# A mixture-of-experts block on one core: at most two indexed stores in flight on GpSimd

## The chip, the cores and the metric

The kernel runs on one core of one Trainium2 chip. The metric is device time in microseconds (us). Before the change three runs took 433.10, 433.55 and 434.32 us (median 433.55); the profiled execution took 433.56 us and its span, from first to last recorded instruction, is 431.8 us.

## The reference, cut to what matters

The input x is 2 sequences of 1024 rows of 128 numbers, float32. One attention layer and one expert layer follow each other, each behind a layer norm, and each adds the layer norm of its result to x:

```
x = x + layernorm(attention(layernorm(x)))
x = x + layernorm(experts(layernorm(x)))

# attention: latent = x @ W_basis.T; causal softmax(latent @ latent.T / 8) weighs the values, then W_o
# experts, per row of its input:
scores = sigmoid(x @ gate_w.T)                  # 64 experts in 8 groups of 8
4 best groups; in them the 8 best experts; their scores / sum * 2.5 -> rw
routed = sum over experts e of rw[e] * (silu(x @ Wg[e].T) * (x @ Wu[e].T)) @ Wd[e].T   # inner size 88
shared = the same with one inner size of 176 and no weight
out    = routed + shared
```

## The kernel before

The 2048 rows are 16 tiles of 128 rows, or 4 quads of 4 tiles. The code is one instruction list per engine, written out by hand; engines wait for each other by semaphores, and each engine works strictly in its own order. The attention of all quads comes first. The expert layer then goes two ways.

Quads 2 and 3 (DENSE) go through all 64 experts: in 11 rounds of 8 steps TensorE multiplies every row with every expert's slice, and the routing weights, zero for experts not chosen, scale the hidden values (lines 1740 to 1742 and 1769).

Quads 0 and 1 (SPARSE, 8 tiles) compute the 8 chosen experts only. VectorE gives each of the 8 x 1024 pairs (row, expert) a slot in an HBM table `pair_x`, sorted by expert (`slots`, line 1337; all 8 tiles at once). `scatter` (line 728) on GpSimd copies the rows of `x2_rows` there: one indexed store per tile t and choice k, 64 in all, each 128 rows of 512 bytes. `scatter(n)` issues two, so there are 32 such pairs, "I0" to "I31" in GpSimd's order; all 8 stores of a tile t count on one semaphore `s_scat[t]`, 16 for each. In GpSimd's order stand: I0, M2 (`write_route` of quad 2), J3 (`mask_groups`), I1, M3 (`write_route` of quad 3), and then I2 to I31 with nothing between them.

The table is read back in a *burst* in the middle of the dense rounds, after round 4 (`burst`, line 1980). SyncE's queue, also in order, holds: the reloads of the dense weights (`reload`, line 620, one per 2 dense steps, each waiting for TensorE to be done with the buffer), three loads of late weights behind each (`gu_w`, `down_w`, line 610), and then, before the reload of weights number 27, eight waits for all stores of all eight tiles (line 634) and the first four loads of `pair_in` from `pair_x` (line 616). TensorE's burst begins with `turn_pairs(0)`, which waits for the first of these loads; the down steps of the last two dense steps stand behind it, and then 64 units of two tiles each (lines 1920, 1942, 1954, 1967), whose results SyncE stores to `pair_y` (line 651). When all are stored, GpSimd's `gather` (line 741, 64 indexed loads) fetches each row's 8 results, and ScalarE and VectorE add them up beside the remaining dense rounds.

Of the kernel before, what the change touches and what calls it, by code (L numbers as in the profile page):

```python
# [54 lines left out]
def build(nc, x, w_basis_t, w_v, b_v, w_o_t, b_o, gate_w_t, gate_bias, w_experts, w_shared_up,  # L55
# [21 lines left out]
    CHOSEN = TOP_GROUPS * GE // 4  # L77
# [17 lines left out]
    with ExitStack() as ctx:  # L95
# [8 lines left out]
        def sem(name):  # L104
            return ctx.enter_context(nc.semaphore(name))
# [220 lines left out]
        s_scat = [sem(f"pairs_scattered{t}") for t in range(ST)]  # L326
# [339 lines left out]
        def _(pool):  # L666
# [61 lines left out]
            def scatter(n):  # L728

                t, half = n // 4, n % 4  # L730
                if n == 0:
                    pool.wait_ge(s_fill, 16 * (PAIR_TILES // 8))
                    pool.wait_ge(s_xn2, len(SPARSE))
                if half == 0:
                    pool.wait_ge(s_slots, t + 1)
                for k in (2 * half, 2 * half + 1):
                    g.indirect_dma_start(  # L737
                        pair_x, bass.IndirectOffsetOnAxis(ap=slots[:, t, k:k + 1], axis=0),
                        x2_rows[:, t, :], None).then_inc(s_scat[t], 16)
# [108 lines left out]
            for what, q, _ in POOL_ORDER:  # L848
                if what in "SX":
                    inv_sqrt(NORMS.index((what, q)), buffer_of(what, q), what == "X")  # L850
                elif what == "D":
                    inv_sqrt_att(q)
                elif what == "B":
                    make_select()
                elif what == "K":
                    make_rank_constants()
                elif what == "I":
                    scatter(q)
                elif what == "P":
                    norm_x(q)  # L860
                elif what == "M":
                    write_route(q)
                elif what == "F":
                    add_bias(q)
                elif what == "J":
                    mask_groups(q)
                elif what == "L":

                    pool.wait_ge(s_shhi, q + 1)
                    n = WD if q == 0 else GATE_AT + REST  # L870
                    g.tensor_tensor(sh_lo[:, q, 0:n], sh_raw[:, q, 0:n], sh_hi[:, q, 0:n],
                                    ALU.subtract).then_inc(s_shlo, 1)
                elif what == "R":
                    split_lo(q)
                elif what == "E":
                    low_part(q)
# [1213 lines left out]
```

## Time and profile before

| | before |
|---|---|
| median of 3 runs | 433.55 us (433.10 to 434.32) |
| profiled execution | 433.56 us |
| its span | 431.8 us |
| TensorE busy | 390.5 us, 90% |
| VectorE busy | 289.1 us, 67% |
| ScalarE busy | 212.9 us, 49% |
| GpSimd busy | 184.6 us, 43% |
| mean granted TensorE clock | 0.971 |

A line of the profile tells start and duration in us from the start of the span, engine (PE is TensorE, DVE VectorE, ACT ScalarE, POOL GpSimd, SP SyncE), line number, operation and the names out<-in; in brackets the idle time of the engine ahead of it and what ended it. "DMA to landing" is the time from the start of the issuing instruction to the moment when the last of its 16 counts has arrived. The granted clock is 1.00 at TensorE's full 2.4 GHz and 0.50 at 1.2 GHz.

### The profile page before, as it was taken

To read this page: it belongs to the slowest core of one execution; us is meant where nothing else is said; L and a number is where in the kernel's file an instruction comes from. 1 tells how busy PE (TensorE), PEld (TensorE's weight loads), DVE (VectorE), ACT (ScalarE), POOL (GpSimd) and SP (SyncE) were. 2 spreads that over 40 slices of the span, in tenths; PEclk is the share of its full clock that TensorE was granted. 3 is DMA by queue.
4 is the path that set the end of the run, shared out by engine and by line. 5 is a ranking of instruction groups with operands and counts; after the bars stand their busy time and mean duration, and the time that the engine had idled before them with its cause. 6 is when DMAs were issued, how large, how long until landed. Compare 5 with 4: busy or idle time off the path is not lost.

```text
span 431.8 us, 7312 instructions
## 1 busy us (share of the span) xinstructions
PE 390.5 (90%) x2023; PEld 297.7 (69%) x2024; DVE 289.1 (67%) x761; ACT 212.9 (49%) x557; POOL 184.6 (43%) x242
## 2 busy tenths in 40 slices
PE   6889996959999999996999999999997999999994
PEld 4779883535566666663899999999665556556563
DVE  6665987655475766672466666654667888888884
ACT  4568885213333333331566666665353444545424
POOL 7683645446777777300000000000577767676001
PEclk9999999666999999998999999999999999999999
DMA  6359300000159987614466566663232222332001
GB/s 174 125 222 403 157 2 1 2 24 31 49 187 305 291 218 202 163 38 134 128 173 183 168 178 185 169 171 101 83 88 85 80 79 80 93 108 63 9 6 49
DMA packets 65467, 54.03 MB, mean 125 GB/s; under 512 B 7013, under 2 KB 61333, under 8 KB 65429
## 3 DMA queue, kind: packets, MB, share of 16 engines
q1 hardware_dynamic: 60469, 44.85, 34.4%
q0 software_dynamic: 4096, 8.40, 6.3%
q10 hardware_dynamic: 864, 0.33, 0.3%
q8 instruction: 18, 0.29, 0.3%
q14 instruction: 20, 0.16, 0.1%
HBM read 31.53 MB, written 22.02 MB: 124 GB/s over the span
## 4 chain that ended last, share of the span: by engine, by line
PE 62%; DVE 12%; POOL 10%; ACT 7%; issue 6%; DMA 2%; POOLq 0%; SPq 0%; DVEq 0%; ACTq 0%
PE ps L1769 12%; PE ps L1942 9%; PE ps L1740 7%; PE ps L1742 7%; PE ps L1741 7%; PE ps L1967 7%; ACT picked L1088 4%; POOL picked L746 4%; PE ps L1920 4%; PE ps L1954 3%; PE ps L1692 2%; POOL xn L807 2%; DVE hid L1311 2%; DVE up_w L1301 2%; DVE picked L1415 1%
## 5 line engine op out<-in xcount | busy, mean ns | idle before, releaser
L746 POOL DMA_INDIRECT picked<-pair_y,slots x64 | 62.7, 980 | 147.2 <-DMA pair_y<-pair_out 128.7
L997 ACT ACTIVATE ps<-ps 128x512 f32<-128x512 f32 (+1 forms) x92 | 51.8, 564 | 114.5 <-PE ps L1742 114.3
L1740 PE MATMUL ps<-x_hi,w_hi 128*128 128x512 f32 (+1 forms) x184 | 98.8, 537 | 10.0 <-DVE hid L1311 8.9
L1769 PE MATMUL ps<-hid,w_raw 128*128 128x512 f32 (+1 forms) x182 | 90.8, 581 | 0.6 <-DVE hid L1311 0.6
L1301 DVE TENSOR_TENSOR up_w<-ps,route_w 128x512 f32<-128x512 f32 (+1 forms) x92 | 61.1, 664 | 39.8 <-PE ps L1742 37.9
L737 POOL DMA_INDIRECT pair_x<-x_rows,slots x64 | 62.5, 977 | 21.0 <-issue 18.9
L1742 PE MATMUL ps<-x_hi,w_lo 128*128 128x512 f32 (+1 forms) x184 | 71.2, 387 | 0.0
L1741 PE MATMUL ps<-x_lo,w_hi 128*128 128x512 f32 (+1 forms) x184 | 70.7, 384 | 0.0
L1311 DVE TENSOR_TENSOR hid<-ps,up_w 128x512 f32<-128x512 f32 (+1 forms) x92 | 61.5, 668 | 7.4 <-ACT ps L997 3.5
L1740 PEld LDWEIGHTS ps<-x_hi,w_hi 128*128 128x128 f32 x184 | 34.8, 189 | 41.7 <-issue 28.0
L1394 DVE COPY pair_ht<-ps 88x256 f32<-88x256 f32 x64 | 26.9, 420 | 37.5 <-PE ps L1954 30.7
L1942 PE MATMUL ps<-gu_w,pair_xt 128*128 x256 | 49.5, 316 | 0.0
L1741 PEld LDWEIGHTS ps<-x_lo,w_hi 128*128 128x128 f32 x184 | 35.0, 190 | 19.2 <-issue 15.0
L1742 PEld LDWEIGHTS ps<-x_hi,w_lo 128*128 128x128 f32 x184 | 34.8, 189 | 7.4
L1769 PEld LDWEIGHTS ps<-hid,w_raw 128*128 128x128 f32 x182 | 34.0, 191 | 8.3 <-issue 1.0
L1967 PE MATMUL ps<-down_w,pair_ht 88*128 x256 | 39.2, 275 | 0.1
L1942 PEld LDWEIGHTS ps<-gu_w,pair_xt 128*128 128x128 f32 x256 | 38.3, 190 | 1.1 <-issue 0.5
L1028 ACT COPY pair_out<-ps 128x256 f32<-128x256 f32 x64 | 23.9, 373 | 22.8 <-PE ps L1967 22.8
L1967 PEld LDWEIGHTS ps<-down_w,pair_ht 88*128 88x128 f32 x256 | 33.6, 191 | 0.3 <-issue 0.3
L1920 PE MATMUL ps<-ident,pair_in 128*128 128x128 f32 x128 | 25.2, 278 | 4.2 <-DMA pair_in<-pair_x 3.8
L1021 ACT ACTIVATE pair_g<-ps 128x176 f32<-128x176 f32 x64 | 20.3, 318 | 14.7 <-PE ps L1942 14.7
L1012 ACT COPY pair_xt<-ps 128x256 f32<-128x256 f32 x64 | 24.1, 377 | 6.3 <-PE ps L1920 6.3
(220 smaller groups left out, 583.7 us busy)
## 6 DMA issues: line engine op xcount, KB each, us to landing
w_raw<-in_w_experts SPq DMA_DIRECT2D x44, 192.0 KB, 2.5
pair_x<-zero SPq DMA_DIRECT2D x16, 512.0 KB, 5.6
pair_in<-pair_x SPq DMA_DIRECT2D x32, 256.0 KB, 2.9
pair_y<-pair_out SPq DMA_DIRECT2D x64, 128.0 KB, 2.1
gu_w<-in_w_experts SPq DMA_DIRECT2D x22, 256.0 KB
down_w<-in_w_experts SPq DMA_DIRECT2D x16, 176.0 KB
pair_x<-x_rows,slots POOLq DMA_INDIRECT x64, 3.5
picked<-pair_y,slots POOLq DMA_INDIRECT x64, 2.5
```

What stands on the lines that cost most here:

```text
L737: g.indirect_dma_start(pair_x, bass.IndirectOffsetOnAxis(ap=slots[:, t, k:k + 1], axis=0), x2_rows[:, t, :], None).then_inc(s_scat[t], 16)
L746: g.indirect_dma_start(picked[:, t % 3, k, :], None, pair_y, bass.IndirectOffsetOnAxis(ap=slots[:, t, k:k + 1], axis=0)).then_inc(s_pick[t ...
L997: a.activation(bank, bank, ACT.Silu).then_inc(s_gated, 1)
L1301: v.tensor_tensor(up_w[:, k % 2, 0:w], ps[:, gate_bank(k) + 1, 0:w], route_w[:, group, 512 * dense_at(q) + lo:512 * dense_at(q) + lo + w], ...
L1311: v.tensor_tensor(hid[:, s % DEEP, 0:w], ps[:, gate_bank(k), 0:w], up_w[:, k % 2, 0:w], ALU.mult).then_inc(s_hid, 1)
L1740: t_.matmul(out_, hi, mhi, start=start, stop=False)
L1741: t_.matmul(out_, hi, mlo, start=False, stop=False)
L1742: return t_.matmul(out_, lo, mhi, start=False, stop=stop)
L1769: t_.matmul(ps[:, acc_bank(q) if lo == 0 else 6, 0:w], weights_[0:n, WD:WD + P], hid[0:n, s % DEEP, 0:w], start=start, stop=stop).then_inc ...
L1920: mm = t_.transpose(ps[:, 4, P * t:P * t + P], pair_in[:, g % 4, 2 * (u % 2) + t, :], ident[:])
L1942: mm = t_.matmul(ps[:, 2 + u % 2, 256 * t:256 * t + 2 * HID], pair_xt[:, u % 2, P * t:P * t + P], own[:, :, :, 0:PACK], start=True, stop=True)
L1967: mm = t_.matmul(ps[:, pair_bank(u), P * t:P * t + P], pair_ht[:, u % 2, P * t:P * t + P], rows[:, bass.ds(at[t], C)], start=True, stop=True)
```

## The change

GpSimd's `scatter` gets a wait ahead of each pair of stores. Ahead of pair `half` of tile t (half 1, 2, 3) it waits until the tile's 2, 4 or 6 earlier stores have landed; ahead of the first pair of tiles 1 to 7 it waits until all 8 stores of the tile before have landed. So at most two stores are in flight, and behind each second one the engine waits for both. Nothing else is changed: 64 stores of the same rows to the same slots, in the same order.

```diff
                 if half == 0:
                     pool.wait_ge(s_slots, t + 1)
+                    if t >= 1:
+                        pool.wait_ge(s_scat[t - 1], 16 * CHOSEN)
+                else:
+                    pool.wait_ge(s_scat[t], 16 * 2 * half)
                 for k in (2 * half, 2 * half + 1):
                     g.indirect_dma_start(
                         pair_x, bass.IndirectOffsetOnAxis(ap=slots[:, t, k:k + 1], axis=0),
```

No instruction changes its place on any engine. On GpSimd, from the first store on, the order before is this (the stores' semaphore for tile t is `pairs_scattered` with the tile's number; `slots_ready` is VectorE's):

```order
L737 DMA pair_x<-x_rows,slots 16384x128 [waits slots_ready,xn2_ready,pairs_cleared]
L737 DMA pair_x<-x_rows,slots 16384x128
L822 TENSOR_TENSOR route<-left,winv 128x512 [waits weight_sum_inverted]
L843 TENSOR_TENSOR masked<-choice,group_in 128x256 [waits route_ready,groups_chosen]
L737 DMA pair_x<-x_rows,slots 16384x128 x2
L822 TENSOR_TENSOR route<-left,winv 128x512 [waits route_t_psum,weight_sum_inverted]
L737 DMA pair_x<-x_rows,slots 16384x128 x4
L737 DMA pair_x<-x_rows,slots 16384x128 [waits slots_ready]
L737 DMA pair_x<-x_rows,slots 16384x128 x7
```

The same place after the change, where every line number is higher by 4:

```order
L741 DMA pair_x<-x_rows,slots 16384x128 [waits slots_ready,xn2_ready,pairs_cleared]
L741 DMA pair_x<-x_rows,slots 16384x128
L826 TENSOR_TENSOR route<-left,winv 128x512 [waits weight_sum_inverted]
L847 TENSOR_TENSOR masked<-choice,group_in 128x256 [waits route_ready,groups_chosen]
L741 DMA pair_x<-x_rows,slots 16384x128 [waits pairs_scattered0]
L741 DMA pair_x<-x_rows,slots 16384x128
L826 TENSOR_TENSOR route<-left,winv 128x512 [waits route_t_psum,weight_sum_inverted]
L741 DMA pair_x<-x_rows,slots 16384x128 [waits pairs_scattered0]
L741 DMA pair_x<-x_rows,slots 16384x128
L741 DMA pair_x<-x_rows,slots 16384x128 [waits pairs_scattered0]
L741 DMA pair_x<-x_rows,slots 16384x128
L741 DMA pair_x<-x_rows,slots 16384x128 [waits pairs_scattered0,slots_ready]
```

Every second store now carries a wait for stores; 31 of the 32 pairs have one, and the first pair of tiles 1 to 7 waits for two semaphores.

## Rows read from the trace of the kernel before

**Rows 1.** The page, part 4: the chain that ended last, shares of the span.

```profile
PE 62%; DVE 12%; POOL 10%; ACT 7%; issue 6%; DMA 2%; POOLq 0%; SPq 0%; DVEq 0%; ACTq 0%
```

**Rows 2.** Busy time by stretch: us, then PE, PEld, DVE, ACT, POOL, PEclk, DMA share, GB/s.

```profile
100.00:121.00 21.00, 19.16 (x61) 12.40 (x62) 9.45 (x15) 7.70 (x15) 16.18 (x17) 0.85 0.14 47
121.00:177.50 56.50, 56.50 (x209) 38.04 (x207) 38.79 (x64) 19.37 (x40) 42.95 (x44) 1.00 0.83 245
177.50:198.50 21.00, 20.43 (x73) 13.35 (x71) 14.58 (x25) 6.78 (x14) 0.00 (x0) 1.00 0.23 65
198.50:206.00 7.50, 3.83 (x9) 1.95 (x10) 0.35 (x2) 0.74 (x2) 0.00 (x0) 0.77 0.57 166
206.00:304.00 98.00, 97.58 (x771) 94.24 (x770) 57.42 (x153) 61.74 (x191) 0.00 (x0) 1.00 0.58 163
```

**Rows 3.** The chain at the burst's start: start, duration, what.

```profile
197.07 0.87 PE ps L1769 x2
...
198.60 0.04 issue
198.63 2.94 DMA pair_in<-pair_x
201.57 0.14 issue
201.71 0.66 PE ps L1920 x2
```

**Rows 4.** Timeline of SyncE's queue around the burst's start: start, duration, what.

```profile
174.86 2.36 SPq L610 DMA_DIRECT2D down_w<-in_w_experts  x2
177.33 21.01 SPq L626 DMA_DIRECT2D w_raw<-in_w_experts  x6
198.63 2.03 SPq L616 DMA_DIRECT2D pair_in<-pair_x  x4
```

**Rows 5.** Timeline of GpSimd at the first stores and the last.

```profile
84.60 1.26 POOL L737 DMA_INDIRECT pair_x<-x_rows,slots  x1 [2.04 <-DVE slots L1337]
86.16 0.97 POOL L737 DMA_INDIRECT pair_x<-x_rows,slots  x1 [0.30 <-issue]
88.72 1.04 POOL L822 TENSOR_TENSOR route<-left,winv 128x512 f32<-128x512 f32 x1 [1.59 <-DVE winv L1277]
90.20 0.63 POOL L843 TENSOR_TENSOR masked<-choice,group_in 128x256 f32<-128x256 f32 x1 [0.44 <-DVE group_in L1255]
91.00 1.00 POOL L737 DMA_INDIRECT pair_x<-x_rows,slots  x1 [0.16 <-issue]
92.30 0.96 POOL L737 DMA_INDIRECT pair_x<-x_rows,slots  x1 [0.30 <-issue]
99.78 1.04 POOL L822 TENSOR_TENSOR route<-left,winv 128x512 f32<-128x512 f32 x1 [6.51 <-DVE winv L1277]
100.97 1.00 POOL L737 DMA_INDIRECT pair_x<-x_rows,slots  x1 [0.16 <-issue]
102.28 0.96 POOL L737 DMA_INDIRECT pair_x<-x_rows,slots  x1 [0.30 <-issue]
...
176.21 1.08 POOL L737 DMA_INDIRECT pair_x<-x_rows,slots  x1 [0.30 <-issue]
```

**Rows 6.** Line 737, the 16 stores from 100 to 121 us.

```profile
DMA to landing us min/median/max: 2.2/2.2/2.3
```

**Rows 7.** Line 737, the 44 stores from 121 to 177.5 us.

```profile
DMA to landing us min/median/max: 2.8/3.8/4.7
```

**Rows 8.** The chain at the first gather, which waits for the last store to pair_y.

```profile
303.37 1.81 DMA pair_y<-pair_out
...
305.25 0.74 issue
```

**Rows 9.** Timeline of VectorE: the slots.

```profile
83.50 0.20 DVE L1337 TENSOR_SCALAR slots<-chosen 128x64 uint32<-128x64 f32 x1
```

**Rows 10.** Timelines of VectorE and GpSimd: a plain instruction that waits.

```profile
337.38 0.18 DVE L1421 BATCH_NORM_AGGREGATE f_mv<-f_stats 128x2 f32<-128x6 f32 x1
...
337.65 0.24 POOL L755 TENSOR_SCALAR f_var<-f_mv 128x1 f32<-128x1 f32 x1 [0.47 <-DVE f_mv L1421]
```

**Rows 11.** Busy time by stretch, at two places where the clock was halved.

```profile
99.30:106.10 6.80, 5.87 (x13) 3.66 (x12) 2.65 (x6) 2.25 (x4) 4.95 (x6) 0.50 0.09 29
198.40:201.70 3.30, 0.00 (x0) 0.02 (x1) 0.46 (x2) 0.00 (x0) 0.00 (x0) 1.00 0.74 222
201.70:205.10 3.40, 2.93 (x7) 1.51 (x8) 0.00 (x0) 0.74 (x2) 0.00 (x0) 0.50 0.53 151
```

## The prediction

> **What bounds the kernel now.** I read the chain first. TensorE carries 62% of it, GpSimd 10% [rows 1]; GpSimd's indexed stores, from 84.60 to 177.29 us, are to be looked for in it and are not where the chain runs. The stretches say why. From 121 to 177.5 us TensorE is busy in 56.50 of 56.50 us at clock 1.00, whatever GpSimd does beside it; in the 21 us behind the last store it is busy for 20.43 and GpSimd for none [rows 2]. Then I looked for whoever waits for the stores. It is SyncE, and only once: its six reloads of dense weights run to 198.34 us (177.33 + 21.01), each held by TensorE; then it passes the eight waits for the stores and issues the first read of the pair table at 198.63 [rows 4]. The chain goes on through exactly this read: TensorE's dense work ends at 197.94, the read lands at 201.57, the burst starts at 201.71 [rows 3]. So the stores have a deadline, SyncE's arrival at 198.34 us. Behind it all is serial: the burst keeps TensorE busy for 97.58 of 98 us [rows 2], and the gathers come behind the burst.
>
> **How much slack the stores have.** The last store starts at 176.21 [rows 5] and lands at most 4.7 us later, the largest landing of its stretch [rows 7]: at 180.9 or before, some 17 us ahead of the deadline. By the median of 3.8 it is 180.0.
>
> **What the change does to GpSimd, part by part.**
>
> *The first two pairs: nothing.* I1 now waits for the two stores of I0. The later of them starts at 86.16; even with the largest quiet landing it is there by 88.7 (84.60's own is of the same kind), and I1 starts at 91.00, held by the two plain instructions ahead of it [rows 5]. M3 (line 822), which the dense quads need, is queued behind I1, but it starts at 99.78 because VectorE's `winv` comes then, after 6.51 us of idle [rows 5]. I2 waits for the second store of I1, issued at 92.30 and landed by about 95; it starts at 100.97 behind M3 anyway. So nothing before 101 us moves, and no instruction of GpSimd other than stores is behind a wait that costs something. Behind I31 stand the gathers, which start at 305 us.
>
> *The pairs I2 to I31: 30 pairs back to back.* Before, a store starts 1.26 us behind the one ahead (0.96 + 0.30), so a pair takes 2.52. After, a pair takes: first start to second start, plus the second store's landing, plus the wake of the engine (from landing to the next pair's first start).
>
> - First to second start behind a pause: 1.31 us, from 100.97 and 102.28 [rows 5]; I take 1.30.
> - Landing: 2.23 us where the other DMA traffic is thin (2.2 to 2.3, 16 stores) [rows 6]; 3.8 us in the stretch with the late weights at 245 GB/s (2.8 to 4.7) [rows 7].
> - Wake: no indexed DMA in the trace waits for another, so I bound it. From below, a plain GpSimd instruction starts 0.09 us after what it waited for (337.38 + 0.18 = 337.56, start 337.65) [rows 10]. From above, the first store starts 0.90 us after the slots are made (83.50 + 0.20, start 84.60) [rows 5, 9], and the first gather 0.8 us after the last landing (303.37 + 1.81 = 305.18; 0.74 of it nothing that the profile names) [rows 8]. In both of these several semaphores are waited for by separate instructions. A plain instruction of the same kind, line 843, starts 0.44 us after the one ahead [rows 5] instead of 0.09, so about 0.35 of the 0.85 belong to the separate wait and 0.5 to the indexed DMA. 23 of the 30 pairs have one wait on the instruction itself: 0.5; seven wait for two: 0.85. The mean is 0.6 (0.58). It lies nearer to the indexed rows than to the plain one, which is right, since it is an indexed DMA that wakes. The range keeps 0.09 and 0.9.
>
> A pair then takes 1.30 + 2.23 + 0.6 = 4.13 us in quiet stretches and 1.30 + 3.8 + 0.6 = 5.70 in the loaded one. The late weights' loads are paced by TensorE's reloads and end with the issue at 177.2 [rows 4], stores or no stores, so the loaded stretch stays at about 121 to 178. From 100.97: 5 quiet pairs to 121.6; 10 loaded to 178.6; 15 quiet to 240.6 (DMA share 0.23 from 177.5 on [rows 2], none of SyncE's behind 198.34, as it stands still). Less the last wake, the last store lands at 240.0.
>
> *SyncE.* It arrives at 198.34 as before and stands in the eight waits until 240.0; seven are long fulfilled, so the first read goes out at about 240.1 instead of 198.63: 41.5 us later. Queued behind it are the other three first reads and the reload of weights 27, which before was issued at 206 and is needed only after the burst: they move with it and cost nothing of their own.
>
> *TensorE.* It runs out of work at 197.94 as before. The two down steps that are ready stand behind the transposes that wait for the read [rows 3], so nothing fills the hole: it grows from 3.8 to about 45 us. From the read on everything is as before, 41.5 us later.
>
> *The clock.* After the hole of 3.8 us the granted clock was 0.50 (1.2 GHz) from 201.7 to 205.1 and 1.00 again behind it; before 99.3 there was a longer patch, 6.8 us at 0.50, in work with holes [rows 11]. The long hole will also be followed by work at 1.2 GHz. 3.4 us of that are paid already; if it is 6.8, another 3.4 us of work at half speed cost 1.7 us more. I take +1.0, between 0 and 1.7. The Trainium skill ("TensorE: Matmul & The Clock Gate", What's actually happening) says that an idle array goes back to the halved clock and leaves it only after being busy again. By that rule the same patch comes whatever the hole's length, and the sum would be 475 rather than 476.
>
> *Gains.* Fewer stores in flight could ease the weights' loads, but TensorE is gap-free at full clock from 121 to 177.5 [rows 2]: nothing to win.
>
> **Sum**, on the profiled execution (433.56 us; 0.01 above the median): 433.56 + 41.5 + 1.0 = 476.1 us, +9.8%.
>
> **The rivals.**
>
> 1. *The landing under load falls back to the quiet one, since only two stores are in flight.* For it: 3.8 us is measured with three in flight (3.8 / 1.26). Against: in the quiet stretch the stores come at the same rate of one per 1.26 us and land in 2.2 [rows 5, 6], so it is the weights' traffic (0.83 against 0.14 of the engines [rows 2]) that makes them late, and that stays. The time: 30 x 4.13 - 0.6 = 123.3 from 100.97 gives 224.3, so 25.7 later: 433.56 + 25.7 + 1.0 = 460.3. The Trainium skill ("DMA: Bandwidth & Descriptors", Latency and other measured facts) says that lighter load on HBM makes the fixed cost of a DMA smaller; taken for the stores' own load, it is this rival. 11%.
> 2. *The wake is that of a plain instruction, 0.09 us.* Pairs take 3.62 and 5.19: 6 quiet to 122.7, 11 loaded to 179.8, 13 quiet to 226.9, last landing 226.8, 28.3 later: 462.9. For it: the wait stands on the store itself for most pairs. Against: both indexed DMAs that were woken took 0.8 or more. 14%.
> 3. *Everything at the upper end*: wake 0.9 and landing 4.7 under load; 4.43 and 6.9: 5 quiet to 123.1, 8 loaded to 178.3, 17 quiet to 253.6, last landing 252.7, 54.2 later: 488.8. 10%.
> 4. *Not slower: the pairs fit into the slack.* SyncE's arrival is the point: (198.34 - 100.97) / 30 = 3.25 us per pair. Up to that pace the waits cost nothing and the time stays 433.6. Against: 1.30 + 2.23 alone is 3.53 with no wake at all, and the smallest landing of either stretch is 2.2 [rows 6, 7]. It would need a store without others about to land in under 1.9 us. 2%; for any gain beyond that no place is seen.
> 5. *The waits don't hold.* Two stores share a semaphore, but the counts waited for (32, 64, 96, 128) are full counts of all stores issued until then, so none can pass early; the order shows the waits on every second store. 1%, 433.6.
>
> **Chances.** Forecast with its neighbourhood 62%, rivals 11, 14, 10, 2 and 1. The forecast's own range is 468 to 483; the 8-in-10 range reaches into rivals 1 to 3: 460 to 487. What a measurement can tell from no change is about 0.3%, 1.3 us. Faster 1%, same 2%, slower 97%.
>
> **What the profile after would show.** Pairs of stores 1.30 us apart, with gaps ended by the DMA of the pair before, every 4.1 us up to 121 and again from 178, every 5.7 between; the last store landing near 240. SyncE's first read of the table at about 240, ended by the stores. TensorE's L1920 waiting some 44 us for the read, then 1.2 GHz for 3 to 7 us. Everything before 100 us unchanged, the burst again about 98 us long, the tail the same length. Wrong would be: a start of M3 later than 99.8; gaps between pairs far from 0.6 us behind the landing; landings of 2.2 beside the weights' traffic; a burst whose length changes.

## The result, and the profile after

The changed kernel takes 474.77 us (median of 10 runs, 470.94 to 476.22); the kernel before took 433.64 us in 10 runs (432.98 to 435.18). The ratio is 1.093, 95% interval 1.091 to 1.096: 41.1 us slower. The forecast was 476.1 us.

The profiled execution took 476.27 us with a span of 474.5 us. The page's part 4, the chain that ended last, answers [rows 1]:

```profile
PE 38%; DMA 20%; POOL 14%; DVE 11%; issue 9%; ACT 6%; POOLq 0%; DVEq 0%; ACTq 0%; SPq 0%
DMA pair_x<-x_rows,slots 19%; PE ps L1946 8%; POOL pair_x L741 6%; PE ps L1971 6%; PE ps L1773 3%; ACT picked L1092 3%; POOL picked L750 3%; PE ps L1924 3%; PE ps L1958 3%; PE ps L1744 2%; PE ps L1746 2%; PE ps L1745 2%; PE ps L1696 2%; DVE hid L1315 1%; DVE up_w L1305 1%
```

Before, TensorE carried 62% of the chain. Now it carries 38%, and the landings of the indexed stores, which were not in the chain's list at all, are its longest item with 19%. The waits of the changed kernel (who, for whom; us in total, times, longest) say who stands still; the first two are of the engines, the third is of SyncE's queue:

```profile
POOL pair_x L741 <- DMA pair_x<-x_rows,slots: 70.2, 29, 5.6
PE ps L1924 <- DMA pair_in<-pair_x: 44.5, 1, 44.5
SPq L634 <- DMA pair_x<-x_rows,slots: 40.8, 3, 15.5
```

GpSimd waits 70.2 us for stores in 29 pieces. Gaps of 0.30 us stood in these 29 places before, 8.7 us in all. Of the 61.5 us that are new, 2 are won back, because the stores take GpSimd a little less time and the last one lands faster (2.3 us against 3.5). So, counted from the first store, the last landing comes 59.5 us later than before (154.6 us behind it against 95.1). Of these, 18.6 us were slack, from the last landing before at 179.7 to SyncE's arrival at 198.34; 40.8 reach SyncE, and from there TensorE: its one wait for the table grew from 3.8 to 44.5 us.

SyncE's timeline shows the same place as [rows 4]:

```profile
176.09 2.16 SPq L610 DMA_DIRECT2D down_w<-in_w_experts  x2
178.36 21.92 SPq L626 DMA_DIRECT2D w_raw<-in_w_experts  x6
241.29 2.03 SPq L616 DMA_DIRECT2D pair_in<-pair_x  x4
```

SyncE arrives at 200.28 (178.36 + 21.92) and issues the first read at 241.29. Before it was 198.34 and 198.63, so 41.0 us of waiting stand against 0.3. The arrival itself is 1.9 us later because this execution started more slowly: its first store starts at 86.58 instead of 84.60. That isn't the change: no added wait stands ahead of the first store, and the kernel with one wait at a tile's start, below, has its first store at 84.48 in one trace and at 86.45 in another.

The pace of the stores, GpSimd's timeline from the third pair on, against [rows 5]:

```profile
102.96 1.00 POOL L741 DMA_INDIRECT pair_x<-x_rows,slots  x1 [0.16 <-issue]
104.26 0.96 POOL L741 DMA_INDIRECT pair_x<-x_rows,slots  x1 [0.30 <-issue]
106.77 0.96 POOL L741 DMA_INDIRECT pair_x<-x_rows,slots  x1 [1.54 <-DMA pair_x<-x_rows,slots]
108.03 0.95 POOL L741 DMA_INDIRECT pair_x<-x_rows,slots  x1 [0.30 <-issue]
111.01 0.96 POOL L741 DMA_INDIRECT pair_x<-x_rows,slots  x1 [2.02 <-DMA pair_x<-x_rows,slots]
```

The second store of a pair starts 1.26 us behind the first, and the next pair starts 1.54 us behind the second's end. At 111.01, where tile 1 begins and the pair waits for two semaphores, it is 2.02.

The chain of the changed kernel has the pieces of a pair one by one (start, duration, what), first ahead of a plain pair, then ahead of a pair at a tile's start, and at last the way into the burst:

```profile
204.12 2.23 DMA pair_x<-x_rows,slots
206.35 0.27 issue
206.61 0.96 POOL pair_x L741
207.57 0.30 issue
207.88 2.23 DMA pair_x<-x_rows,slots
210.14 0.70 issue
210.85 0.96 POOL pair_x L741
...
238.95 2.25 DMA pair_x<-x_rows,slots
241.29 2.95 DMA pair_in<-pair_x
244.24 0.14 issue
244.37 0.67 PE ps L1924 x2
```

Landing 2.23 us, wake 0.27 us with one wait, and 0.74 us with two (210.85 less 207.88 + 2.23). The chain runs from one pair's second store to the next pair's, and the first read goes out 0.1 us after the last landing (238.95 + 2.25 = 241.20).

By stretch, with the columns of [rows 2]:

```profile
121.00:177.50 56.50, 56.50 (x208) 37.96 (x207) 38.36 (x64) 19.68 (x41) 18.41 (x20) 1.00 0.80 213
198.50:244.00 45.50, 1.36 (x5) 0.45 (x3) 1.72 (x3) 0.74 (x2) 21.02 (x22) 0.56 0.15 46
248.80:346.80 98.00, 97.58 (x771) 94.24 (x770) 57.43 (x153) 61.80 (x191) 0.00 (x0) 1.00 0.57 163
346.80:474.50 127.70, 112.56 (x430) 74.54 (x428) 98.71 (x211) 56.86 (x151) 70.38 (x82) 0.99 0.23 67
```

The loaded stretch has 20 stores instead of 44, and TensorE is as full as before. Then 45.5 us in which TensorE works for 1.4. The burst's 98 us keep TensorE busy for 97.58 us, exactly as before, and behind it come 127.7 us to the end; before it was 127.8 (431.8 less 304). All of the loss, other than the 2 us of this execution's slower start, is in the hole.

### The profile page after: what moved, and what is told of

Its sections match the earlier page's. It is cut to its first block, busy times and chain, and to the rows that moved or that the text cites. A ratio compares the mean times of both kernels' runs of the same rounds, so it can differ in the third digit from the quotient of the medians.

```text
span 474.5 us, 7319 instructions
## 1 busy us (share of the span) xinstructions
PE 393.7 (83%) x2023; PEld 300.3 (63%) x2024; DVE 289.3 (61%) x761; ACT 212.9 (45%) x557; POOL 183.8 (39%) x242
## 4 chain that ended last, share of the span: by engine, by line
PE 38%; DMA 20%; POOL 14%; DVE 11%; issue 9%; ACT 6%; POOLq 0%; DVEq 0%; ACTq 0%; SPq 0%
DMA pair_x<-x_rows,slots 19%; PE ps L1946 8%; POOL pair_x L741 6%; PE ps L1971 6%; PE ps L1773 3%; ACT picked L1092 3%; POOL picked L750 3%; PE ps L1924 3%; PE ps L1958 3%; PE ps L1744 2%; PE ps L1746 2%; PE ps L1745 2%; PE ps L1696 2%; DVE hid L1315 1%; DVE up_w L1305 1%
## 5 line engine op out<-in xcount | busy, mean ns | idle before, releaser
L741 POOL DMA_INDIRECT pair_x<-x_rows,slots x64 | 61.9, 967 | 82.3 <-DMA pair_x<-x_rows,slots 70.2
L1315 DVE TENSOR_TENSOR hid<-ps,up_w 128x512 f32<-128x512 f32 (+1 forms) x92 | 61.5, 668 | 7.4 <-ACT ps L1001 3.5
L1924 PE MATMUL ps<-ident,pair_in 128*128 128x128 f32 x128 | 25.2, 278 | 45.0 <-DMA pair_in<-pair_x 44.5
L1390 DVE TENSOR_TENSOR pair_h<-ps,pair_g 128x176 f32<-128x176 f32 x64 | 20.9, 327 | 49.0 <-ACT pair_g L1025 49.0
L1924 PEld LDWEIGHTS ps<-ident,pair_in 128*128 128x128 f32 x128 | 16.3, 145 | 46.5 <-issue 45.5
```

Of the source, the lines that this page charges most:

```text
L741: g.indirect_dma_start(pair_x, bass.IndirectOffsetOnAxis(ap=slots[:, t, k:k + 1], axis=0), x2_rows[:, t, :], None).then_inc(s_scat[t], 16)
L1315: v.tensor_tensor(hid[:, s % DEEP, 0:w], ps[:, gate_bank(k), 0:w], up_w[:, k % 2, 0:w], ALU.mult).then_inc(s_hid, 1)
L1924: mm = t_.transpose(ps[:, 4, P * t:P * t + P], pair_in[:, g % 4, 2 * (u % 2) + t, :], ident[:])
```

## The experiments

In the ratios below, each kernel is compared with the kernel before, run on the same chip. The waits that are added stand in GpSimd's `scatter` unless told otherwise.

**One wait at a tile's start.** Edit to the changed kernel:

```diff
-                if half == 0:
-                    pool.wait_ge(s_slots, t + 1)
-                    if t >= 1:
-                        pool.wait_ge(s_scat[t - 1], 16 * CHOSEN)
+                if n == 0:
+                    pool.wait_ge(s_slots, ST)
+                elif half == 0:
+                    pool.wait_ge(s_scat[t - 1], 16 * CHOSEN)
```

> The changed kernel, but GpSimd waits for all slots once, ahead of the first store; so the first pair of tiles 1 to 7 waits for one semaphore and not for two. Theory (the second wait is an instruction of its own and costs the difference seen in the changed kernel's trace, 0.70 to 0.72 us of wake against 0.27): all 29 wakes 0.27, 7 x 0.43 = 3.0 us less, 471.8 us against 474.8. Rival (what is slow is the start of another tile's rows or semaphore, not the number of waits): wakes at tile borders stay near 0.7, time 474.8.

Measured: 471.8 us, ratio 1.087 (1.083 to 1.091). GpSimd's timeline at the start of tile 1:

```profile
107.44 0.96 POOL L741 DMA_INDIRECT pair_x<-x_rows,slots  x1 [1.54 <-DMA pair_x<-x_rows,slots]
108.70 0.95 POOL L741 DMA_INDIRECT pair_x<-x_rows,slots  x1 [0.30 <-issue]
```

The pair at this border starts after 1.54 us of idle like the quiet pairs within a tile, not after 2.02. Of the seven borders of this trace four have 1.54, and at the three in the loaded stretch a later landing makes it longer; in the chain, the wake behind the landing is 0.27 us in all 29 waits, the seven borders among them. So the second wait cost 0.47 us each (0.74 less 0.27), and a new tile's semaphore or rows cost nothing. In time this is 3.0 us between the medians.

It was run a second time, beside the changed kernel itself:

> The changed kernel with one wait at tile borders once more, now beside the changed kernel. Theory: 3.0 us below the changed kernel of this call. Rival: as the changed kernel.

> The changed kernel once more, beside the next one on the same chip. The same ratio as before, 1.093.

Measured: 472.18 us, ratio 1.086 (1.081 to 1.090), and for the changed kernel 474.75 us, 1.090 (1.085 to 1.095). The medians differ by 2.6 us, as expected in sign and size. The two intervals overlap a little both times, so the 3 us rest on the trace's seven wakes more than on the times.

**Four stores in flight.** The stores of even and of odd pairs count on semaphores of their own. Edit to the kernel before (not shown: the slots are waited for once, ahead of the first store, the stores count on `own[t]`, and SyncE waits for both semaphores of every tile):

```diff
+                own = (s_scat, s_scat_odd)[half % 2]
+                if half >= 2:
+                    pool.wait_ge(own[t], 16 * 2)
+                elif t >= 1:
+                    pool.wait_ge(own[t - 1], 16 * 4)
```

> Four stores in flight: the stores of alternate pairs count on semaphores of their own, and each pair waits for the pair before the last. SyncE waits on 16 semaphores instead of 8 (about 0.6 us more by 0.07 each). Theory (what costs is the landing behind the deadline of SyncE's arrival at 198 us): quiet pairs keep 2.5 us, loaded ones take (1.26 + 4.2 + 0.27) / 2 = 2.9, the last store lands near 186 and is still hidden: 433.6 + 0.6 = 434.2. Rival (a wait on a store costs something of its own that shows in the time, by the changed kernel 41.1 / 31 = 1.3 us each): about 474.

Measured: 435.24 us, ratio 1.001 (0.999 to 1.003). The waits do bind under load, as GpSimd's timeline shows:

```profile
122.08 0.96 POOL L744 DMA_INDIRECT pair_x<-x_rows,slots  x1 [0.30 <-issue]
123.35 0.96 POOL L744 DMA_INDIRECT pair_x<-x_rows,slots  x1 [0.30 <-issue]
124.61 1.20 POOL L744 DMA_INDIRECT pair_x<-x_rows,slots  x1 [0.30 <-issue]
127.33 0.96 POOL L744 DMA_INDIRECT pair_x<-x_rows,slots  x1 [1.52 <-DMA pair_x<-x_rows,slots]
```

In the quiet stretch a wait that is already fulfilled costs nothing (the gap stays 0.30); under load 14 stores wait, with gaps of up to 2.1. The last store starts at 185.9 instead of 176.2, where its landing was expected. Ten microseconds of delay on GpSimd, and none in the time: it is the deadline that decides, not the waits.

**One store in flight.** Every store waits for the one before. Edit to the kernel before (not shown: the slots are waited for once, ahead of the first store):

```diff
                 for k in (2 * half, 2 * half + 1):
+                    if k:
+                        pool.wait_ge(s_scat[t], 16 * k)
+                    elif t >= 1:
+                        pool.wait_ge(s_scat[t - 1], 16 * CHOSEN)
```

> One store in flight: each waits for the one before. Theory (pace = start to landing + 0.27; the landing under load is made by the late weights' traffic): 2.50 us per store when quiet, 4.3 from 121 to 178; 8 + 13 stores to 178, then 39 x 2.5 and some 3 us for reloads: last landing about 278, 79 us past the deadline: 513. Rival (the landing under load is long because several stores are in flight): 60 x 2.5 = 150, last landing 251, 486.

Measured: 512.85 us, ratio 1.181 (1.178 to 1.184), and the first read at 278.58 where 278 was expected. The stores' landings from 121 to 177.5 us:

```profile
DMA to landing us min/median/max: 2.2/4.0/6.1
```

With one store in flight they are no shorter than with two (2.2/3.9/6.2 in the changed kernel) or three to four ([rows 7], median 3.8). So stores in flight together don't make each other's landings longer to any extent seen here, and rival 1 of the prediction falls. Quiet, a store takes 2.49 us from start to start:

```profile
241.16 0.96 POOL L741 DMA_INDIRECT pair_x<-x_rows,slots  x1 [1.53 <-DMA pair_x<-x_rows,slots]
243.65 0.96 POOL L741 DMA_INDIRECT pair_x<-x_rows,slots  x1 [1.53 <-DMA pair_x<-x_rows,slots]
```

**The late weights behind the stores.** Edit to the changed kernel, in SyncE's queue: no `load_late(3)` behind the reloads, and

```diff
                 if n == BEFORE - 1:
-                    load_late(len(late))
                     for t in range(ST):
                         sp.wait_ge(s_scat[t], 16 * CHOSEN)
+                    load_late(len(late))
```

> The changed kernel, but SyncE loads all 38 late weights behind its waits for the stores instead of beside them (three behind each reload). Theory (their traffic makes the stores land late): landings from 121 to 178 fall from a median of 3.9 to 2.2 to 2.5, pairs take 3.9 us, the last store lands at 221 or so instead of 241. Then 8.4 MB of weights at 245 to 400 GB/s, 21 to 34 us, ahead of the reads: 476 to 490 in all. Rival (the landings are long for another reason, such as TensorE's or VectorE's work at that time): they stay near 3.9, the last store near 241, and the whole comes to 496 to 510.

Measured, one run: 511.02 us. The stores from 121 to 177.5 us, now 26 of them:

```profile
DMA to landing us min/median/max: 2.2/2.4/3.1
```

The median falls from 3.9 to 2.4 with nothing changed but that traffic (213 GB/s moved in the stretch before, 76 now). The slow landings were made by the weights' loads; whether they meet the stores at the DMA engines or in HBM, no run tells. The total was expected 20 us too low and lies just above the rival's range, for another reason, which SyncE's timeline shows:

```profile
228.05 21.90 SPq L610 DMA_DIRECT2D gu_w<-in_w_experts  x22
250.57 22.88 SPq L610 DMA_DIRECT2D down_w<-in_w_experts  x16
273.49 2.18 SPq L616 DMA_DIRECT2D pair_in<-pair_x  x4
```

The stores are done at 228, later than the 221 expected, and the 38 loads, three in flight, take 45 us where 21 to 34 were expected. For their 8.65 MB (22 x 256 KB and 16 x 176 KB) that is some 190 GB/s.

**The waits at the last tile only.** The change's waits on the four pairs of tile 7, none on the others.

```diff
-                    if t >= 1:
+                    if t == ST - 1:
                         pool.wait_ge(s_scat[t - 1], 16 * CHOSEN)
-                else:
+                elif t == ST - 1:
                     pool.wait_ge(s_scat[t], 16 * 2 * half)
```

> The kernel before, with the waits of the change ahead of the four pairs of the last tile only. Theory (slack of some 17 us up to SyncE's arrival at 198): from 166 us on 2 pairs of 5.7 and 2 of 4.3, last landing near 186, hidden: 433.6, no change. Rival (each wait costs 1.3 us of the time, as 41.1 / 31): 4 x 1.3 = 5 us, 439.

Measured: ratio 1.001 (0.997 to 1.004), no difference. The last store starts at 187.8, 11.6 us later than before. SyncE arrives at 198.59 and reads at once:

```profile
180.34 18.25 SPq L626 DMA_DIRECT2D w_raw<-in_w_experts  x5
198.88 2.03 SPq L616 DMA_DIRECT2D pair_in<-pair_x  x4
```

**The waits at the last three tiles.** As above with `t >= ST - 3`, twelve pairs.

> The kernel before, with the waits ahead of the twelve pairs of the last three tiles only. Theory (only what lands past 198 counts): from 147 us on 5.5 pairs of 5.7 to 178, 6.5 of 4.2, last landing near 205, 7 us past the deadline: 440.6. Rival (each wait costs 1.3 us): 12 x 1.3 = 16, 450. A clock left at 1.2 GHz longer behind the longer hole would add up to 1.7 to the theory's.

Measured: 445.02 us, ratio 1.022 (1.015 to 1.028), that is 9.4 us (6.7 to 12.1). SyncE:

```profile
182.94 13.77 SPq L626 DMA_DIRECT2D w_raw<-in_w_experts  x4
210.50 2.03 SPq L616 DMA_DIRECT2D pair_in<-pair_x  x4
```

The read goes out at 210.5, 5 us later than expected. The mechanism holds, with the first read 11.9 us later than before, while the last tile's waits moved it by 0.3. The rival's 16 us lie outside the interval, the theory's 7 inside. The loaded pairs were sized too small again, as in the prediction: the four from 149.85 to 176.32 took 6.6 us each, not 5.7.

**Early reads.** The kernel before, without the change. SyncE's waits for the stores and its first four reads move ahead of the reload of weights 26:

```diff
             for n in range(2 * SETS, BEFORE):
-                if n == BEFORE - 1:
+                if n == BEFORE - 2:
```

> The kernel before, without the change; SyncE waits for the stores and issues the first four reads of the pair table one reload earlier, ahead of the reload of weights 26 instead of 27. Theory (the hole of 3.8 us at the burst's start is the read behind SyncE's arrival at 198, and SyncE arrives at the reload before at 193.5, 13 us behind the last landing): reads land at 197, the hole goes, and with it the 3.4 us at 1.2 GHz behind it (1.7 us): 433.6 - 3.8 - 1.7 = 428.1. Rival (the reload of weights 26, now behind the reads, or the reads beside it hold TensorE): 432 to 434.

Measured: 427.22 us, ratio 0.983 (0.978 to 0.987): faster than both kernels. SyncE's timeline and then the chain:

```profile
179.41 14.58 SPq L626 DMA_DIRECT2D w_raw<-in_w_experts  x5
194.28 2.02 SPq L616 DMA_DIRECT2D pair_in<-pair_x  x4
```

```profile
197.20 0.86 PE ps L1769 x2
198.06 0.23 PE ps L1920 x2
198.29 0.02 issue
198.31 0.38 ACT pair_xt L1012
```

The transposes follow the dense work without a gap, and the stretch behind is at full clock (columns of [rows 11], where the start of the burst ran at 0.50):

```profile
198.00:201.40 3.40, 2.94 (x14) 1.74 (x13) 0.98 (x2) 0.74 (x2) 0.00 (x0) 1.00 0.61 157
```

The span is 426.6 us against 431.8, 5.2 less; the hole (3.8) and half of 3.4 us at 1.2 GHz (1.7) make 5.5. The ratio says 7.5 us (5.5 to 9.5); the 2 us that the median has beyond the trace aren't explained.

**Reads two reloads earlier** (`n == BEFORE - 3`).

> The kernel before with the reads of the pair table two reloads earlier. Theory (one reload earlier the reads already land before TensorE asks): as with one reload earlier, ratio 0.983 to 0.988. Rival (an arrival at 189 comes so near the last landing at 181, or holds up two reloads, that part of it is lost): 0.99 or more.

Measured: 428.39 us, ratio 0.985 (0.981 to 0.988). The same: once the reads land before TensorE asks, more lead gives nothing.

**Early reads with two stores in flight**, the changed kernel with the edit of the early reads.

> The changed kernel with the reads of the pair table one reload earlier, as in the kernel with early reads. Theory (with two stores in flight it is the last landing at 241 that sets the reads, not SyncE's arrival, so an earlier arrival gives nothing, and the patch at 1.2 GHz comes behind the hole all the same): no difference from the changed kernel within 0.3%. Rival (the early reads give their 5.5 us in either kernel): 469 us, ratio 1.081.

Measured: 473.42 us, ratio 1.090 (1.085 to 1.095); the changed kernel beside it had 1.090. The first read goes out at 237.62, with the last landing, though SyncE stood ready from 192.5:

```profile
183.21 9.29 SPq L626 DMA_DIRECT2D w_raw<-in_w_experts  x3
237.62 2.03 SPq L616 DMA_DIRECT2D pair_in<-pair_x  x4
```

What gives 7 us in the one kernel gives nothing in the other, since the late side of the wait is another one.

Side by side, each kernel's profiled execution and the first read of the table in it:

| kernel | first read, us | profiled execution, us | difference | ratio of all runs |
|---|---|---|---|---|
| before | 198.6 | 433.6 | 234.9 | 1 |
| waits at the last tile | 198.9 | 433.6 | 234.8 | 1.001 |
| four in flight | 197.5 | 433.7 | 236.2 | 1.001 |
| waits at the last three tiles | 210.5 | 446.9 | 236.4 | 1.022 |
| two in flight, one wait at borders | 232.6 | 468.0 | 235.3 | 1.087 |
| the same, second time | 238.2 | 473.2 | 235.0 | 1.086 |
| two in flight (the change) | 241.3 | 476.3 | 235.0 | 1.093 |
| the same, second time | 239.4 | 475.7 | 236.3 | 1.090 |
| two in flight, early reads | 237.6 | 472.4 | 234.8 | 1.090 |
| one in flight | 278.6 | 513.6 | 235.0 | 1.181 |

Over 80 us of delay the time from the first read to the end stays between 234.8 and 236.4 us. The waits act on the time through this one read. (With the late weights behind the stores the difference is 237.5; with early reads and no waits TensorE doesn't wait for the read, so it says nothing there.) The table also shows why single executions of one kernel differ: the two of one wait at borders lie 5.6 us apart in their first reads and 5.3 in their times.

## Why the prediction was right, point by point

*What bounds.* Right. The deadline is SyncE's arrival; with waits at the last tile the last store starts at 187.8 and costs nothing, with waits at the last three tiles the read goes out at 210.5 and the cost is 9.4 us. The slack in the trace was 18.6 us, where "some 17" was forecast from the largest landing.

*The first two pairs, and M3: nothing.* Right. M3 starts at 101.76 for the same reason as before, 6.51 us of idle for `winv`, and the shift of 2 us against 99.78 was there at the first store. By the letter of the forecast a start later than 99.8 was a sign of being wrong; the shift shows that it has to be read from the first store.

*The pace.* The sum of the 30 pairs was hit to a microsecond, 138.2 us (102.96 to 241.20) where 139.0 was forecast, but its terms were not: step and wake were 7.5 us too much, the landings 6.7 us too little. That these cancelled is luck, and so is the fit of the total to some 1 us; the mechanism is not.

- First to second start: 1.26 us, not 1.30. Only a pair that follows another instruction without waiting has 1.30. 30 x 0.04 = 1.2 us too much.
- The wake: 0.27 with one wait and 0.74 with two, where 0.5 and 0.85 were taken from two rows with a string of waits [rows 8, 9]. Over the 29 wakes this is 22 x 0.27 + 7 x 0.74 = 11.1 us against 29 x 0.6 = 17.4: 6.3 us too much. The forecast had named gaps far from 0.6 us as a sign of being wrong, and this one came. The split of the 0.85 into an indexed DMA's own part and a separate wait's part was the right thought with the wrong sizes: 0.27 and 0.47 rather than 0.5 and 0.35.
- The landing under load: the 10 pairs from 122.26 to 181.43 took 5.92 us each against 5.70, although the wake in them was smaller than assumed. Less 1.26 and a mean wake of 0.41 (seven of 0.27, three of 0.74), that leaves 4.25 us from the second store's start to its landing, 4.5 us more than forecast over the ten pairs. The step that failed is the use of 3.8, the median of single landings where the engine doesn't wait. What enters the sum is the mean landing of the second stores, the tail included: by the trace the ten second ones took 4.3 in the mean, two of them 5.8 and 6.2, the ten first ones 3.7. Before, no recorded landing of that stretch was over 4.7. Why the tail is longer with waits is not shown.
- The landing behind 178: the 6 pairs from 181.43 to 206.61 took 4.20 us each; the quiet ones before 122 and behind 206 took 3.88. The forecast took 4.13 for all of them. The slower ones end soon after the last dense reload, issued at about 200; that the reloads disturb them fits the kernel with the late weights behind the stores (reloads alone beside the stores, median 2.4, at most 3.1), but it was not tried by itself.

*The loaded stretch keeps its place.* Right: the last late weights are issued at 178.3, 177.2 before, with the 2 us of the start in it.

*TensorE's hole.* 44.5 us; "about 45" was forecast.

*The clock.* The forecast added 1.0 us; it was nothing. (The longer patch that it takes as its upper end lies from 99.3 to 106.1, not before 99.3 [rows 11].) The clock behind the hole:

```profile
241.30:244.30 3.00, 0.00 (x0) 0.00 (x0) 0.00 (x0) 0.00 (x0) 0.00 (x0) 0.50 0.61 182
244.30:247.90 3.60, 3.07 (x7) 1.67 (x8) 0.00 (x0) 0.74 (x2) 0.00 (x0) 0.50 0.49 139
247.90:252.00 4.10, 4.10 (x25) 3.13 (x25) 1.07 (x4) 1.56 (x5) 0.00 (x0) 1.00 0.37 112
```

3.6 us of work at 1.2 GHz behind a hole of 44.5 us, 3.4 behind one of 3.8 [rows 11]. From the burst's first transposes (201.71 before, 244.37 after) to its first gate products, which the chains of the kernel before and of the changed one show next, it is 4.39 and 4.46 us:

```profile
206.10 0.60 PE ps L1942 x4
248.83 0.60 PE ps L1946 x4
```

The rule quoted from the Trainium skill ("TensorE: Matmul & The Clock Gate", What's actually happening), by which the sum was 475, was the better of the two; the trace agrees with it.

*Rival 1, shorter landings with fewer in flight:* refuted on both sides. One store in flight leaves the median at 4.0; taking the weights' traffic away brings it to 2.4. The rule of the Trainium skill ("DMA: Bandwidth & Descriptors", Latency and other measured facts) on lighter load agrees with the trace for the traffic of others here (210 to 245 GB/s against 76), not for the stores' own.

*Rival 2, a plain instruction's wake:* refuted, 0.27 is not 0.09, but it was nearer than the forecast's 0.5. With the measured wake and first step (mean 0.38 and 1.26) and the landings as forecast, pairs of 3.87 and 5.44 would have ended near 233, which is some 468 us; the longer landings filled the rest.

*Rivals 3 to 5:* the upper end was not reached; the waits hold and cost more than the slack. Rival 4's figure of 3.25 us per pair fits the runs without being met by one: four in flight takes 2.90 us per pair from the third pair on and waits at the last tile 2.95, both without loss; waits at the last three tiles take 3.68 and cost 9.4 us.

## What to carry to other kernels

A limit on transfers in flight turns a throughput (1.26 us a store) into a round trip (start to start, landing, wake), and what it costs is the round trips' sum less the distance to the first instruction that needs them all; so look for that deadline first, then count round trips. Size a round trip by the mean landing in the traffic that runs beside it, the tail included, not by the median of landings that nobody waits for (4.25 us against 3.8 here), and keep waits on one semaphore where they can be. And look at the other side of the same wait: moving the waiting queue's reads ahead of one reload made the kernel before 1.7% faster, in the changed one nothing, because there the stores were late.

## What the runs showed of the hardware that was not expected

- An indexed store on GpSimd that carries one wait starts 0.27 us after the last landing (one and two in flight); with a second wait ahead of it, 0.74. A wait that is already fulfilled and is carried by the store adds nothing to the 0.30 between stores (four in flight, quiet stretch).
- An indexed store of 64 KB lands 2.2 us after its start with one, two or four in flight, in quiet; beside the weight loads (210 to 245 GB/s moved in all) the median is 3.8 to 4.1 in all of them, with single ones at 6 where one or two are in flight.
- 38 loads of 176 to 256 KB, three in flight and with little beside them, took 45 us, some 190 GB/s, while all DMA of the kernel before reached 245 GB/s with these loads in it [rows 2].
- A hole of 44.5 us costs TensorE's clock no more than one of 3.8 us: 3.6 and 3.4 us of work at 1.2 GHz.
